# A decoder layer on one core: another order of the work on every engine, written out entry by entry

### What does this kernel compute?

```python
x = _layernorm(x + attn(x, W_qkv, W_out))              # segments of 128 queries, 64 keys each
x = _layernorm(x + xattn(x, ctx, Wq, bq, ..., bo))      # 77 keys
logits = x @ router_w; e = argmax(logits)               # 14 experts
weight = softmax(logits)[e]
moe = (gelu(x @ w1[e] + b1[e]) @ w2[e] + b2[e]) * weight
x = _layernorm(x + moe)
```

### What does the change do?

All lists become fully written out, with an order of their own for each batch and each tile; the repeated tables and the tile tables are gone. The table of left-out waits becomes one from a wait's name to the batches in which it is still made; an empty tuple leaves it out everywhere. Some waits that were left out everywhere are made again in some batches, as `bank:k0`, `bank:qx0` and `act_gelu.1`, and many that were always made are left out in some.

```diff
 HELD = {
-    "act_gate_exp.2", "act_gelu.1", "act_logits.1", "act_logits.2", "act_probT.2:00", "act_probT.2:10",
...
+    "act_exp.1:3": (0, 1, 2, 3, 4, 5, 6, 7, 9, 11, 13, 14, 15),
+    "act_exp.1:4": (0, 2, 3, 4, 5, 6, 7, 8, 11, 12, 13, 15),
...
+    "act_gelu.1": (1, 4, 9, 10, 28, 35, 39), "act_logits.1": (), "act_logits.2": (),
...
+    "bank:k0": (2, 3, 6), "bank:kx0": (5, 8, 11), "bank:oa0": (0, 2, 8, 13, 14), "bank:oa1": (0, 6, 8),
...
 def wait(eng, sig, b, k=None, held="", part=""):
 
-    if isinstance(b, int) and b < 0 or held in HELD or f"{held}:{part}" in HELD:
-        return
+    for name in (held, f"{held}:{part}"):
+        if b < 0 or name in HELD and b not in HELD[name]:
+            return
     eng.wait_ge(sig.sem, sig.at(b, k))
...
-        STEADY, PERIOD = range(2, 8), 2
-        PE_FIRST = """
...
+        PE_WORK = """
...
+            probT40:1 probT41:1 x1T0:2 probT50:1 ox0:1 probT51:1 qx0:2 attend4:1 attend5:1 scores2:2 probT00:3
+            ox1:1 scores3:2 probT01:3 k0:4 attend0:3 scores4:2 probT10:3 probT11:3 oa0:3 attend1:3 scores5:2
...
-        DVE_ORDER = """
-            reciprocal1@2 max2@3 less_max2@3 ox1@4 stats20@4 max3@3 mean20@4 less_max3@3 r_first0@5 sum2@3
...
+        DVE_WORK = """
...
+            r_is_max0:7 less_max1:10 ln21:7 r_weigh0:7 stats20:8 sum1:10 reciprocal1:10 max2:9 mean20:8 less_max2:9
+            ox1:8 r_first0:7 r_onehot0:7 max3:9 less_max3:9 sum2:9 oa0:10 max4:9 reciprocal2:9 less_max4:9 sum3:9
...
-        PE_TILES = "y@2 hid@0 rows@-1"
-        ACT_TILES = "wa@-2 rows@-2 gelu@-1"
-        DVE_TILES = "eps@1 bias@0 wd@-4 res@0 stat@0 norm@1 agg@0"
-        POOL_TILES = "gather@-3 pow@3 put@4"
-        SP_TILES = "slots@-2 bias_row@-2"
...
-        def in_order(first, table, last, tiles):
+        def in_order(work):
 
-            for entry in first.split():
+            for entry in work.split():
                 what, b = entry.split(":")
                 yield (*named(what), int(b))
```

More of the change, by code:

```diff
@@ L335, in decoder_layer @@
-        """
[L336 to L343, removed]
@@ L422, in decoder_layer @@
-        """
-        POOL_FIRST = """
-            kblk0:0 consts:0 kblk0:1 scale0:0 scale1:0 scale0:1 rstd10:0 rstd11:0 kxblk0:0 kblk0:2 scale1:1 scale2:0
-            scale3:0 x1r0:0 scale4:0 rstd10:1 rstd11:1 scale5:0 kxblk0:1 scale0:2 scale1:2 rstd20:0
-        """
-        POOL_ORDER = """
-            scale2@3 r_count0@5 x1r0@3 scale3@3 kblk0@1 rstd10@2 rstd11@2 scale4@3 r_count_tile1@5 scale5@3
-            kxblk0@2 scale0@1 r_count_tile2@5 r_count_tile3@5 rstd21@4 rstd20@3 scale1@1 x1r0@2 kblk0@0 rstd21@3
-            scale2@2 scale3@2 scale4@2 rstd10@1 rstd11@1 enter0@5 scale5@2 scale0@0 r_less_max0@3 kxblk0@1
-            scale1@0 enter1@5 rstd20@2
@@ L451, in decoder_layer @@
-        """
-        SP_LAST = """
-            load_x0:15 load_xres0:14 store_x0:10 store_x1:10 place_v0:13 load_e0:13 place_v1:13 place_v2:13 load_e1:13
-            place_v3:13 place_v4:13 load_e2:13 place_v0:14 load_e3:13 place_v1:14 load_xres0:15 store_x0:11 store_x1:11 place_v2:14
-            place_v3:14 place_v4:14 place_v0:15 place_v1:15 store_x0:12 store_x1:12 store_x0:13 place_v2:15
-            place_v3:15 place_v4:15 slots:0 slots:1 bias_row:0 slots:2 slots:3 slots:4 slots:5 store_x1:13
-            bias_row:1 store_x0:14 bias_row:2 slots:6 slots:7 bias_row:3 bias_row:4 store_x1:14 store_x0:15
-            store_x1:15 slots:8 slots:9 bias_row:5 slots:10
@@ new lines, in decoder_layer @@
+        """
+        ACT_WORK = """
+            k0:0 q0:0 exp0:0 k0:1 v0:0 exp1:0 q0:1 probT00:0 probT01:0 vx0:0 exp0:1 probT10:0 probT11:0 take_o0:0
+            take_o1:0 k0:2 kx0:0 x1T0:0 exp1:1 probT00:1 probT01:1 qx0:0 v0:1 take_o0:1 probT10:1 exp2:0 probT11:1
+            exp3:0 take_o1:1 q0:2 probT20:0 exp4:0 probT21:0 vx0:1 probT30:0 probT31:0 take_o2:0 take_o3:0 exp5:0
+            v0:2 exp0:2 probT40:0 probT41:0 x1T0:1 probT50:0 probT51:0 take_o4:0 exp1:2 qx0:1 take_o5:0 probT00:2
+            probT01:2 exp2:1 take_o0:2 probT10:2 probT11:2 exp3:1 take_o1:2 k0:3 probT20:1 exp4:1 q0:3 exp5:1
+            probT21:1 v0:3 probT30:1 rt0:0 probT31:1 kx0:2 vx0:2 exp0:3 rt1:0 take_o2:1 take_o3:1 probT40:1 x1T0:2
+            probT41:1 exp1:3 probT50:1 probT51:1 qx0:2 take_o4:1 take_o5:1 probT00:3 exp2:2 probT01:3 k0:4 exp3:2
+            take_o0:3 probT10:3 probT11:3 exp4:2 probT20:2 rt0:1 take_o1:3 q0:4 probT21:2 exp5:2 probT30:2
+            probT31:2 v0:4 take_o2:2 take_o3:2 rt1:1 probT40:2 exp0:4 probT41:2 x1T0:3 take_o4:2 probT50:2
+            probT51:2 vx0:3 exp1:4 qx0:3 take_o5:2 probT00:4 probT01:4 take_o0:4 exp2:3 probT10:4 probT11:4 exp3:3
+            take_o1:4 exp4:3 k0:5 probT20:3 q0:5 exp5:3 probT21:3 gate_exp0:1 v0:5 vx0:4 probT30:3 rt0:2 probT31:3
+            kx0:4 take_o2:3 exp0:5 rt1:2 take_o3:3 x1T0:4 probT40:3 probT41:3 exp1:5 probT50:3 probT51:3 qx0:4
+            take_o4:3 take_o5:3 exp2:4 probT00:5 probT01:5 k0:6 exp3:4 take_o0:5 probT10:5 probT11:5 exp4:4
+            probT20:4 take_o1:5 rt0:3 q0:6 exp5:4 probT21:4 probT30:4 probT31:4 v0:6 take_o2:4 take_o3:4 exp0:6
+            probT40:4 probT41:4 take_o4:4 x1T0:5 rt1:3 vx0:5 probT50:4 probT51:4 exp1:6 qx0:5 take_o5:4 probT00:6
+            probT01:6 exp2:5 take_o0:6 probT10:6 probT11:6 k0:7 exp3:5 take_o1:6 probT20:5 exp4:5 probT21:5 rt0:4
+            q0:7 gate_exp0:3 v0:7 exp5:5 probT30:5 probT31:5 kx0:6 take_o2:5 vx0:6 exp0:7 rt1:4 take_o3:5 probT40:5
+            x1T0:6 probT41:5 probT50:5 probT51:5 exp1:7 qx0:6 take_o4:5 take_o5:5 exp2:6 probT00:7 probT01:7 k0:8
+            exp3:6 take_o0:7 probT10:7 probT11:7 take_o1:7 exp4:6 probT20:6 probT21:6 q0:8 probT30:6 probT31:6
+            rt0:5 exp5:6 v0:8 take_o2:6 take_o3:6 exp0:8 probT40:6 probT41:6 take_o4:6 rt1:5 probT50:6 x1T0:7 vx0:7
+            probT51:6 exp1:8 qx0:7 take_o5:6 probT00:8 probT01:8 exp2:7 take_o0:8 probT10:8 probT11:8 k0:9 exp3:7
+            probT20:7 take_o1:8 exp4:7 q0:9 probT21:7 probT30:7 gate_exp0:5 probT31:7 kx0:8 exp5:7 take_o2:7
+            take_o3:7 probT40:7 v0:9 vx0:8 rt0:6 x1T0:8 probT41:7 exp0:9 rt1:6 probT50:7 probT51:7 exp1:9 qx0:8
+            take_o4:7 take_o5:7 exp2:8 probT00:9 probT01:9 probT10:9 k0:10 take_o0:9 probT11:9 exp3:8 take_o1:9
+            exp4:8 rt0:7 probT20:8 q0:10 probT21:8 probT30:8 probT31:8 exp5:8 v0:10 take_o2:8 take_o3:8 rt1:7
+            exp0:10 probT40:8 probT41:8 take_o4:8 vx0:9 x1T0:9 probT50:8 probT51:8 exp1:10 qx0:9 take_o5:8
+            probT00:10 probT01:10 exp2:9 take_o0:10 probT10:10 probT11:10 exp3:9 take_o1:10 k0:11 probT20:9
+            probT21:9 exp4:9 q0:11 exp5:9 v0:11 gate_exp0:7 probT30:9 rt0:8 probT31:9 kx0:10 vx0:10 take_o2:9
+            probT40:9 exp0:11 take_o3:9 x1T0:10 probT41:9 rt1:8 probT50:9 probT51:9 exp1:11 qx0:10 take_o4:9
+            take_o5:9 probT00:11 exp2:10 probT01:11 k0:12 probT10:11 take_o0:11 probT11:11 exp3:10 rt0:9 probT20:10
+            probT21:10 take_o1:11 exp4:10 q0:12 probT30:10 take_o2:10 exp5:10 probT31:10 v0:12 rt1:9 exp0:12
+            probT40:10 vx0:11 take_o3:10 x1T0:11 probT41:10 probT50:10 probT51:10 exp1:12 qx0:11 take_o4:10
+            take_o5:10 probT00:12 probT01:12 exp2:11 probT10:12 probT11:12 exp3:11 q0:13 take_o0:12 take_o1:12
+            probT20:11 exp4:11 k0:13 probT21:11 v0:13 gate_exp0:9 take_o2:11 probT30:11 probT31:11 exp5:11 kx0:12
+            vx0:12 take_o3:11 rt0:10 exp0:13 probT40:11 rt1:10 probT41:11 x1T0:12 take_o4:11 probT50:11 probT51:11
+            exp1:13 qx0:12 take_o5:11 exp2:12 probT00:13 probT01:13 probT10:13 take_o0:13 k0:14 probT11:13 exp3:12
+            rt0:11 exp4:12 take_o1:13 probT20:12 probT21:12 q0:14 probT30:12 probT31:12 take_o2:12 exp5:12
+            take_o3:12 exp0:14 v0:14 probT40:12 probT41:12 x1T0:13 vx0:13 probT50:12 rt1:11 probT51:12 exp1:14
+            qx0:13 probT00:14 take_o4:12 take_o5:12 probT01:14 exp2:13 take_o0:14 k0:15 probT10:14 exp3:13
+            probT11:14 exp4:13 q0:15 take_o1:14 probT20:13 probT21:13 exp5:13 probT30:13 probT31:13 vx0:14
+            gate_exp0:11 probT40:13 probT41:13 take_o2:13 kx0:14 exp0:15 take_o3:13 rt0:12 take_o4:13 probT50:13
+            x1T0:14 probT51:13 exp1:15 qx0:14 v0:15 probT00:15 take_o5:13 rt1:12 exp2:14 probT01:15 probT10:15
+            exp3:14 probT11:15 take_o0:15 rt0:13 take_o1:15 probT20:14 probT21:14 exp4:14 probT30:14 vx0:15
+            probT31:14 take_o2:14 x1T0:15 rt1:13 take_o3:14 exp5:14 qx0:15 probT40:14 probT41:14 probT50:14
+            probT51:14 take_o4:14 exp2:15 exp3:15 exp4:15 take_o5:14 probT20:15 probT21:15 exp5:15 probT30:15
+            probT31:15 rt0:14 gate_exp0:13 take_o2:15 probT40:15 take_o3:15 probT41:15 take_o4:15 probT50:15
+            probT51:15 wa:0 rows:0 rt1:14 take_o5:15 wa:1 rows:1 gelu:0 wa:2 rows:2 rows:3 rt0:15 rt1:15 wa:3
+            gelu:1 wa:4 rows:4 gelu:2 gate_exp0:15 rows:5 gelu:3 wa:5 gelu:4 wa:6 rows:6 gelu:5 wa:7 rows:7 gelu:6
```

(117 more changed lines are left out.)

218 lines of the change are left out of this document (152 added, 66 removed), and 75 rows, old and new, of the table HELD.

### What did one profiled run look like?

How to read it: one execution, slowest core, us unless ns; L and a number is a source line. 1 busy time by engine, 2 the same in 40 slices (tenths; PEclk the granted TensorE clock), 3 DMA queues, 4 the chain that set the end, 5 groups by cost and what they waited for, 6 DMA issues and landing times.

```text
span 608.1 us, 16688 instructions
## 1 busy us (share of the span) xinstructions
PE 566.9 (93%) x5604; PEld 478.7 (79%) x5604; DVE 463.3 (76%) x1071; ACT 342.3 (56%) x842; POOL 409.6 (67%) x555
## 2 busy tenths in 40 slices
PE   7989999999998998899889899978969999999994
PEld 6767888887787787688678778757869999999993
DVE  4878999998998998699689889863545556566574
ACT  2466667666665664575457566544635555555551
POOL 4546774785785776577468676764676678678685
PEclk9999999999999999999799999958999999999998
DMA  6653152252342433235034322104323333233210
GB/s 205 216 188 88 45 139 53 77 139 69 77 118 73 96 102 89 42 83 160 22 77 110 89 60 59 30 13 100 81 72 95 78 84 95 73 95 102 73 57 2
DMA packets 78852, 53.65 MB, mean 88 GB/s; under 512 B 39206, under 2 KB 71338, under 8 KB 78768
## 3 DMA queue, kind: packets, MB, share of 16 engines
q1 hardware_dynamic: 73424, 43.90, 27.4%
q0 software_dynamic: 5344, 8.67, 4.9%
HBM read 40.55 MB, written 14.13 MB: 90 GB/s over the span
## 4 chain that ended last, share of the span: by engine, by line
PE 61%; issue 13%; POOL 10%; DVE 8%; another core or an unknown queue 3%; ACT 2%; SPq 1%; DMA 1%; POOLq 1%; DVEq 0%; ACTq 0%
PE ps_r L831 15%; PE ps_r L748 12%; PE ps_r L815 5%; PE ps_r L913 4%; PE ps_s L770 4%; PE ps_s L967 4%; PE ps_r L983 3%; PE ps_s L761 3%; POOL out L1622 3%; PE ps_r L890 3%; POOL rs L1630 2%; PE ps_r L803 2%; PE ps_r L908 2%; POOL xg L1616 2%
## 5 line engine op out<-in xcount | busy, mean ns | idle before, releaser
L1507 POOL TENSOR_TENSOR prob<-prob,rden 128x616 f32<-128x616 f32 (+1 forms) x96 | 138.4, 1446 | 75.9 <-DVE rden L1181 75.0
L1010 ACT COPY probT<-ps_r 128x512 f32<-128x512 f32 x192 | 86.7, 480 | 48.4 <-PE ps_r L748 44.8
L1149 DVE TENSOR_REDUCE mx<-ps_s 128x8 f32<-128x616 f32 (+1 forms) x96 | 89.0, 927 | 21.5 <-PE ps_s L761 10.4
L1030 ACT ACTIVATE prob<-prob 128x616 f32<-128x616 f32 (+1 forms) x96 | 79.4, 834 | 32.5 <-DVE prob L1160 32.5
L1169 DVE TENSOR_REDUCE den<-prob 128x8 f32<-128x616 f32 (+1 forms) x96 | 88.3, 920 | 11.8 <-ACT prob L1030 10.6
L967 PEld LDWEIGHTS ps_s<-xgT,w1b 128*128 128x128 f32 x720 | 88.8, 195 | 9.4 <-issue 7.3
L967 PE MATMUL ps_s<-xgT,w1b 128*128 128x128 f32 x720 | 90.1, 279 | 6.4 <-DVE w1b L587 4.4
L1160 DVE TENSOR_TENSOR prob<-ps_s,mx 128x616 f32<-128x616 f32 (+1 forms) x96 | 89.8, 936 | 4.9 <-PE ps_r L748 3.5
L748 PE MATMUL ps_r<-ident,prob 128*128 128x128 f32 (+1 forms) x576 | 89.0, 283 | 2.0 <-POOL prob L1507 1.3
L983 PE MATMUL ps_r<-w2s,hT 128*128 x360 | 86.4, 384 | 1.2 <-ACT hT L1127 0.6
L748 PEld LDWEIGHTS ps_r<-ident,prob 128*128 128x128 f32 (+1 forms) x576 | 67.3, 144 | 16.5 <-issue 8.9
...
...
## 6 DMA issues: line engine op xcount, KB each, us to landing
...
```

Of the source, the lines that this page charges most:

```text
L1010: nc.scalar.copy(probT[0:rows, par, first:last], src[0:rows, 0:last - first]).then_inc(pT_copied[kind].sem, 1)
L1030: nc.scalar.activation(prob[:, n % 3, 0:width], prob[:, n % 3, 0:width], ACT.Exp, scale=SCALE).then_inc(exp_done[kind].sem, 1)
L1149: nc.vector.tensor_reduce(m, s, axis=AX, op=ALU.max).then_inc(max_done[kind].sem, 1)
L1507: nc.gpsimd.tensor_tensor(p, p, rden[:, par, 0:heads, None].to_broadcast([P, heads, width]), ALU.mult).then_inc(scaled[kind].sem, 1)
```

### What were the times without the change?

| | us |
|---|---|
| median of 3 runs (lowest, highest) | 583.71 (582.14, 585.36) |
| span of the profiled execution | 608.1 |
| TensorE busy in it | 566.9 (93%) |
| VectorE busy | 463.3 (76%) |
| GpSimd busy | 409.6 (67%) |
| ScalarE busy | 342.3 (56%) |

### What was expected?

TensorE was taken to bound the kernel; of about 30 us (18.5 us idle, 11.9 us clock) about a quarter, 7 us, was expected to be won, giving 577 us, range 564 to 589 us.

### Faster or slower?

The edit cost 3.1% of the run time.

The changed kernel takes 603.18 us (598.93 to 607.15, 4 runs) against 584.54 us before: ratio 1.0314, 95% interval 1.027 to 1.0357. It is slower by 18.6 us, where 577 us and "faster" were forecast. The four runs lie near 599 us and near 607 us, two each; the profiled execution is the one of 607.15 us.

What follows compares the result with a forecast made beforehand.

Steps and rivals of the forecast that it cites:

- Where TensorE has no gap there is nothing to win.: Stretch from 494 to 532 us: TensorE busy for all 38.00 us at full clock, so no gain was expected there.
- The waits left out take no arithmetic away and mostly come from engines that aren't the bound.: Whole kernel: leaving out waits removes no arithmetic and mostly concerns engines other than TensorE; no separate size was given.
- The stock of 30 us: TensorE, 228 to 304 and 380 to 456 us: 18.5 us idle plus 11.9 us from lowered clock, about 30 us at most.
- The gain in the attention stage: About a quarter of the 30 us, 7 us, nearly all in the stretches 228 to 304 and 380 to 456 us.
- So the busy time stays.: All engines: the same work runs in another order, so only idle time and clock can change.
- The way to the other side: Attention stage: four more 2.3 us stalls, nothing won at the transition, 593 us; slower by over 0.5% had chance 0.23.

### Why was the prediction wrong?

The prediction was a gain of 7 us to 577 us; measured were 603.2 us against 584.5 us. **The main cause is the new order of the expert tiles' entries.** With it put back on all engines, the attention stage left as changed, the kernel took 588.3 us; the kernel before with the new tile order alone took 606.0 us. Put into that kernel of 588.3 us on VectorE alone, the new tile order made 604.3 us; on GpSimd alone it made 598.9 us, on SyncE alone 588.1 us.

*"Where TensorE has no gap there is nothing to win."* True, but the step that failed is what was made of it: the expert stage (45 tiles of tokens, the last third of the span) was dropped from the sum, both as a gain and as a loss, though all its lists were rewritten. A stage without gaps has everything to lose. With the fixed tile pattern put back GpSimd waited only 2.0 us for VectorE there; in the changed kernel it waits 25.1 us. The expert stage takes 202.1 in place of 183.3 us, and TensorE waits 10.9 us for gathers of token rows, where a profile of the unchanged kernel has 1.8 us. Of the 18.8 us by which the stage is longer, 13.0 are idle time of TensorE and 5.8 are its busy time, which grows from 171.97 to 177.78 us for the same matmuls, at a mean granted clock of 0.98 in place of 1.00 from its first to its last expert matmul. The lower clock follows the stops: with VectorE's new list alone, 16 matmuls behind an idle time of 5.17 us took 3.75 us at a granted clock of 0.50 (1.2 GHz), where 16 of the same kind just ahead of it had taken 1.95 us at 1.00 (2.4 GHz).

*"The waits left out take no arithmetic away and mostly come from engines that aren't the bound."* Taken over the whole span GpSimd was busy for 67%, and I read it as not the bound. In the expert stage alone, with the fixed pattern, little of it is free: 135.2 us of work and 37.0 us of gaps that no other engine's work ends, of 183.3 us. VectorE and GpSimd wait for each other there, VectorE for GpSimd's powers (41.8 us in all with the fixed pattern) and GpSimd for what VectorE makes, and TensorE waits for both. That VectorE's or GpSimd's order by itself loses the time is shown by the runs with one list changed. On which path it reaches TensorE is read from the traces, and it isn't one path: in the changed kernel mostly the gathers (10.9 us); with VectorE's new list alone VectorE's copies of the first layer's weights (9.3 us) and its bias additions (3.5 us), with no wait for gathers; with GpSimd's alone the additions (8.7 us).

Two displacements in VectorE's list were seen to stop another engine. Its small operation ahead of GpSimd's power stands behind an addition that waits for TensorE, in 26 of 44 tiles; with VectorE's new list alone one of them started 5.83 us after its input in place of 0.20 us, and GpSimd waited 4.85 us for it. And a weight copy stood behind two normalisations that wait for GpSimd, and TensorE waited 5.17 us for it. The page "Perfetto Trace Analysis" of the Trainium skill, section "Tensor Engine Instruction (MATMUL, LD_WEIGHTS)", says that VectorE, ScalarE and GpSimd are strict first-in-first-out, while TensorE may pull a weight load ahead. The trace agrees: in the first example nothing behind the addition started on VectorE during its wait of 2.00 us. These examples weren't isolated by a run; which of the displaced entries costs most stays open, as does why the list of GpSimd and that of VectorE together cost no more than the latter alone.

*The stock of 30 us.* It was read from one profile of the kernel before, with a span of 608.1 us, where the timed runs took 584 us. A second profile, span 584.9 us, has TensorE full from 228 to 304 us at full clock, and in the four stretches (228 to 304 and 380 to 456 us) 0.02 + 0.02 + 3.76 + 1.27 = 5.1 us of idle time and 34.24 x 0.18 = 6.2 us for the clock of 0.82: 11 us where I had counted 30. The expert stage begins 18.2 us earlier in it; with the last two stretches moved by as much, to 361.8 to 437.8 us, it is 13 us. I had noted the 24 us between span and median, and still took the stock from the longer one.

*The gain in the attention stage.* Forecast were 7 us, nearly all ahead of and at the transition. With the new order there and the old tiles, the ratio to before is 1.0049 (1.003 to 1.0068): no gain, a small loss. TensorE's waits on ScalarE's cross-attention copy, 8.7 us in the first profile, weren't the typical state: the second has 0.6 us. The first expert matmul starts at 404.2 us in that kernel, against 399.6 us before.

*"So the busy time stays."* It didn't on VectorE: 475.0 us after the change against 463.1 us in the second profile of before, and 475.1 us with the old tiles, so this belongs to the attention stage, where VectorE is busy for 36 of 38 us in the stretches from 228 to 304 us. The new order puts layer norm's last operations, 64 in all, next to GpSimd's scaling of the softmax. They took 36.3 us in place of 25.8 us: 19 of the 64 now start while a scaling runs, before none did, and 12 of the 19 take 0.66 to 2.34 us in place of about 0.4 us. That this is why the attention stage lost rather than won is likely but was not isolated by a run.

*The way to the other side.* I gave 593 us, by four more stalls of 2.3 us in the attention stage. The one such stall that I had read took 2.78 us, and the two later profiles show none ahead of the maxima from 225 to 262 us. The loss was twice the 9 us, and most of it in the other stage: 16.8 us in the expert stage and 3.7 us ahead of it, in the profiles.

Two theories of mine fell on the way. That TensorE asks for the gathered rows too early: asking one tile earlier in an otherwise regular order cost 4.1 us, and with the old tile order on TensorE and ScalarE the kernel still took 604.5 us. And that VectorE's list is the only cause: GpSimd's list alone costs 10.6 us too.
